# A two-layer attention and mixture-of-experts kernel: rows weighted in the expert tile, stored as pairs, and combined partly inside the second attention

## The edit

- Each routed row carries, beside its 128 features and its 8 slots for the place, 8 slots for the weight (ROW grows from 136 to 144). The weight is found while routing, from a tanh on ScalarE and four small VectorE operations (`route_tanh`, `route_weights`), instead of from Exp and a reciprocal ahead of the loop. Scatters wait for it too.
- In the loop VectorE picks place and weight together, adds the bias, multiplies the rows by their weight, and computes their product with the mixing vector, which is stored in a 129th column (OW = 132). The two rows of a token lie side by side in `placed`, so one load per batch brings both.
- The additions of AB to X and the products with `mixa`, which ran ahead of the loop in four turns, run inside the first 8 turns of the loop, 4 token tiles each.
- The combination is now sum, subtraction, gate (tanh in place of Sigmoid) and addition on VectorE and ScalarE alone, without GpSimd. In the first feed-forward only batch 0 is combined before the second attention; batch 1 is combined in its prologue, batches 2 and 3 in the steps of its first batch.
- Batch 2 of the first feed-forward has its scatters in three parts like batches 0 and 1. Tables of the second attention are loaded during the first, O and the attention's buffers lie elsewhere, and two of its small stores are issued by ScalarE. The output is stored in halves of a batch.

```diff
 MAXT = NT * P // TILE
 NTILES = 2 * MAXT + EXPERTS - 1
 DEPTH = 3
-ROW = P + EXPERTS
+ROW = P + 2 * EXPERTS
+OW = P + 4
 REGION = NT * P + TILE
 SPARE = (EXPERTS - 1) * TILE
...
             g_steps.chain(e, e.tensor_scalar(out, var, EPS, None, ALU.add))
             return e.tensor_tensor(out, out, mhalf[:, 0:out.shape[1]], ALU.pow)
-        ROUTES = [(0, 0, TPB), (1, 0, TPB), (2, 0, TPB), (3, 0, GROUP), (3, GROUP, TPB)]
         LATE = 3
+        ROUTES = [[(0, 0, TPB), (1, 0, TPB), (2, 0, TPB), (3, 0, GROUP), (3, GROUP, TPB)],
+                  [(0, 0, TPB), (1, 0, TPB), (2, 0, TPB), (3, 0, GROUP), (3, GROUP, TPB)]]
+        ROUTE_BUFFER = [[0, 0, 0, 1, 2], [0, 0, 0, 1, 2]]
+        ALL_ROUTES = [u for phase in ROUTES for u in phase]
+        ALL_BUFFERS = [n for phase in ROUTE_BUFFER for n in phase]
+        NEXT = len(ROUTES[0])
         UNIT_JOBS = {TPB: [("fx", 0), ("fx", 1), ("fa", 0), ("fa", 1), ("fa", 2), ("fc", 0)],
                      GROUP: [("fx", 0), ("fa", 0), ("fa", 1), ("fc", 0)]}
         ROUTE_BANKS = [0, 1, 2, 3, 5, 4]
         def unit_of(g):
-            return ROUTES[g % len(ROUTES)]
+            return ALL_ROUTES[g]
...
             for at, T in (("statistics", 12), ("roots", 13), ("normalise", 13), ("fx", 13), ("fa", 14), ("choose", 15), ("fc", 16), ("scatter0", 17), ("scatter1", 18),
                           ("scatter2", 19)):
                 A_ROUTE[g, at] = T + TPB * g
-        for at, T in (("statistics", 28), ("roots", 29), ("normalise", 29), ("fx", 29), ("fa", 30), ("choose", 30), ("fc", 31)):
+        for at, T in (("statistics", 28), ("roots", 29), ("normalise", 29), ("fx", 29), ("fa", 30), ("choose", 30), ("fc", 31),
+                      ("scatter0", 33), ("scatter1", 34)):
             A_ROUTE[2, at] = T
         for at, T in (("statistics", 32), ("roots", 32), ("normalise", 33), ("fx", 33), ("fa", 34), ("choose", 34), ("fc", 35)):
             A_ROUTE[3, at] = T
         def a_route(T, at):
-            return [g for g in range(LATE + 1) if A_ROUTE.get((g, at)) == T]
+            return [g for g in range(NEXT - 1) if A_ROUTE.get((g, at)) == T]
         def a_jobs(T):
...
                 for part in range(3):
                     for g in a_route(T, f"scatter{part}"):
                         scatter(e, g, part, 3)
-                if T == CHUNKS + 1:
-                    scatter(e, 2, 0, TPB)
-            for part in (1, 2):
-                scatter(e, 2, part, TPB)
-            roots(e, LATE + 1)
-            for part in range(3, TPB):
-                scatter(e, 2, part, TPB)
-            scatter(e, LATE)
+            roots(e, NEXT - 1)
+            scatter(e, 2, 2, 3)
+            scatter(e, NEXT - 2)
...
         ff = ExitStack()
         XNR3 = sb("XNR3", [P, GROUP, ROW], scope=ff)
         w2r = sb("w2r", [P, EXPERTS * FC, P], scope=ff)
+        HOT8 = sb("HOT8", [P, NTILES, EXPERTS], scope=ff)
+        BI = sb("BI", [P, EXPERTS], I32, ff)
+        filler = sb("filler", [P, 8], scope=ff)
+        O = sb("O", [P, NT, 2, OW], scope=ff)
...
-        TMP = sb("TMP", [P, TPB, P], scope=ff)
+        TMP = sb("TMP", [P, GROUP, P], scope=ff)
...
-        YG = sb("YG", [P, DEPTH, 2, P], scope=ff)
-        DT = sb("DT", [P, 2, EXPERTS], scope=ff)
-        DTF = sb("DTF", [P, 2], scope=ff)
+        YT = sb("YT", [P, 2, P], scope=ff)
+        YG = sb("YG", [P, DEPTH, 2, OW], scope=ff)
+        DT = sb("DT", [P, 2, 2, EXPERTS], scope=ff)
+        DTF = sb("DTF", [P, DEPTH, 2, 2], scope=ff)
...
-        O = sb("O", [P, 2, NT, P], scope=ff)
...
             n = size_of(g)
             if not part:
                 e.wait_ge(r_ranked, g + 1)
+                pass_wait(e)
+                e.wait_ge(r_weighted, g + 1)
                 pass_wait(e)
...
             v_steps.chain(e, e.scalar_tensor_tensor(out=lg, in0=r1, scalar=-3.0e38, in1=lg, op0=ALU.mult, op1=ALU.add))
-            one_hot(e, n, C2[:, ts], R2)
+            one_hot(e, n, C2[:, 0:n], R2)
+            if g:
+                e.wait_ge(r_tanh, g)
+            e.tensor_tensor(gap[:, 0:n], C2[:, 0:n], C1[:, 0:n], ALU.subtract).then_inc(r_gap, 1)
             e.tensor_tensor(rs, r1, r2, ALU.add).then_inc(r_hot, 1)
             e.wait_ge(r_hot, g + 1)
-            to = rows_of(g)[:, :, P:ROW]
+            to = rows_of(g)[:, :, P:P + EXPERTS]
             v_steps.chain(e, e.tensor_tensor(to, rs, every(tok[:, ts], n), ALU.mult))
-            v_steps.chain(e, e.scalar_tensor_tensor(out=to, in0=r2, scalar=float(NT * P), in1=to, op0=ALU.mult, op1=ALU.add))
-            last = size_of(g - 1) if g % len(ROUTES) else TPB
+            v_steps.chain(e, e.scalar_tensor_tensor(out=to, in0=r2, scalar=1.0, in1=to, op0=ALU.mult, op1=ALU.add))
+            last = TPB if g in (0, NEXT) else size_of(g - 1)
             v_steps.chain(e, e.tensor_copy(BASE[:, 0, :], BASE[:, last, :]))
...
+        def route_tanh(e, g):
+            n = size_of(g)
+            e.wait_ge(r_gap, g + 1)
+            if g:
+                e.wait_ge(r_weighted, g)
+            e.activation(TW[:, 0:n], gap[:, 0:n], ACT.Tanh, scale=0.5).then_inc(r_tanh, 1)
+        def route_weights(e, g):
+            n = size_of(g)
+            r1, r2, rs, rk = [m[:, 0:n, :] for m in (R1, R2, LG, RK)]
+            e.wait_ge(r_tanh, g + 1)
+            v_steps.add(e.tensor_tensor(rk, r2, r1, ALU.subtract))
+            v_steps.chain(e, e.tensor_tensor(rs, r2, r1, ALU.add))
+            v_steps.chain(e, e.scalar_tensor_tensor(out=rk, in0=rk, scalar=0.5, in1=every(TW[:, 0:n], n), op0=ALU.mult, op1=ALU.mult))
+            e.scalar_tensor_tensor(out=rows_of(g)[:, :, P + EXPERTS:ROW], in0=rs, scalar=0.5, in1=rk,
+                                   op0=ALU.mult, op1=ALU.add).then_inc(r_weighted, 1)
+            e.wait_ge(r_weighted, g + 1)
...
-                with e.Fori(0, BATCH) as i:
-                    self.oload.wait(e, i, -1)
-                    pass_wait(e)
-                    for k in range(2):
-                        e.dma_start(O[:, k, bass.ds(i * TPB, TPB), :],
-                                    placed[bass.ds(i * SEQ + k * (NT * P), SEQ), :].rearrange("(t p) d -> p t d", p=P)).then_inc(self.oload.sem, 16)
+                for i in range(BATCH):
+                    e.dma_start(O[:, i * TPB:(i + 1) * TPB, :, :].rearrange("p t k c -> p t (k c)"),
+                                placed[2 * i * SEQ:2 * (i + 1) * SEQ, :].rearrange("(t p k) c -> p t (k c)", p=P, k=2)).then_inc(self.oload[i].sem, 16)
             def gpsimd(self, e):
                 e.wait_ge(self.begin, 1)
-                self.scaled.prime(e)
-                self.differ.prime(e)
                 for g in self.routes:
                     scatter(e, g)
                 with e.Fori(0, NTILES // DEPTH) as i:
                     for k in range(DEPTH):
-                        self.yread.wait(e, i, k)
+                        self.ready.wait(e, i, k)
                         pass_wait(e)
...
+                        route_tanh(e, g)
...
                     self.hidden(e, i, DEPTH - 1)
-                with e.Fori(0, BATCH) as i:
-                    self.z.wait(e, i, 0)
-                    ts = bass.ds(i * TPB, TPB)
-                    e.activation(ZA[:, ts], ZA[:, ts], ACT.Sigmoid, bias=mixb[:, 0:1]).then_inc(self.gate.sem, 1)
+                e.activation(warm[:, :], mixh[:, :], ACT.Tanh)
+            def open_gate(self, e, i):
+                self.z.wait(e, i + 1)
+                ts = slice(i * TPB, (i + 1) * TPB)
+                e.activation(ZA[:, ts], ZA[:, ts], ACT.Tanh, bias=mixh[:, 0:1], scale=0.5).then_inc(self.gate.sem, 1)
             def jobs(self):
...
-                    ts = bass.ds(i * TPB, TPB)
-                    v_steps.add(e.tensor_tensor(X[:, ts, :], X[:, ts, :], AB[:, ts, :], ALU.add))
-                    st(e.tensor_tensor(TMP[:, :, :], AB[:, ts, :], mixa[:, None, :].to_broadcast([P, TPB, P]), ALU.mult))
-                    st(e.tensor_reduce(ZA[:, ts], TMP[:, :, :], AX.X, ALU.add))
-                v_steps.end(BATCH)
                 self.b2bank.wait(e, 2)
                 e.tensor_copy(b2all[:, :, :].rearrange("p x n -> p (x n)"), pairC[:, :]).then_inc(self.b2read.sem, 1)
                 self.b2read.wait(e, 1)
-                self.ex.wait(e, 1)
-                st(e.tensor_scalar(C1[:, :], C3[:, :], 1.0, None, ALU.add))
-                st(e.reciprocal(C1[:, :], C1[:, :]))
-                e.tensor_tensor(C2[:, :], C3[:, :], C1[:, :], ALU.mult).then_inc(self.wd.sem, 1)
-                self.wd.wait(e, 1)
-                with e.Fori(0, NTILES // DEPTH) as i:
-                    v_steps.loop(i, 2 * DEPTH)
-                    def place(k):
-                        self.load[k].wait(e, i, 0)
-                        v_steps.chain(e, e.tensor_tensor(DT[:, :, :], XG[:, k, :, P:ROW],
-                                                         HOT8[:, bass.ds(i * DEPTH + k, 1), :].to_broadcast([P, 2, EXPERTS]), ALU.mult))
```

(178 more changed lines are left out.)

125 lines of the change are left out of this document (58 added, 67 removed).

## What the kernel has to compute

```python
def _L0_ffn_ref(x, ln_g, ln_b, abel_w, abel_b, gate_w_moe, gate_b_moe, w1, b1, w2, b2, gens, mix_w, mix_b):
    B, S, D, E, K, NROT = (2, 256, 128, 8, 2, 3)
    DF = 4 * D
    EPS = 1e-05
    residual = x
    mu = jnp.mean(x, axis=-1, keepdims=True)
    var = jnp.mean((x - mu) ** 2, axis=-1, keepdims=True)
    xn = (x - mu) * jax.lax.rsqrt(var + EPS) * ln_g + ln_b
    abel = jax.nn.gelu(xn @ abel_w + abel_b, approximate=False)
    logits = xn @ gate_w_moe + gate_b_moe
    tw, ti = jax.lax.top_k(logits, K)
    tw = jax.nn.softmax(tw, axis=-1)
    onehot = (ti[..., None] == jnp.arange(E)).astype(tw.dtype)
    wdense = jnp.sum(tw[..., None] * onehot, axis=2)
    h = jax.nn.gelu(jnp.einsum('bsd,edf->besf', xn, w1) + b1[None, :, None, :], approximate=False)
    eo = jnp.einsum('besf,efd->besd', h, w2) + b2[None, :, None, :]
    moe = jnp.einsum('besd,bse->bsd', eo, wdense)
    rot = expm(gens[0])
    for i in range(1, NROT):
        rot = rot @ expm(gens[i])
    nonabel = moe @ rot
    combined = jnp.concatenate([abel, nonabel], axis=-1)
    g = jax.nn.sigmoid(combined @ mix_w + mix_b)
    return residual + abel * (1.0 - g) + nonabel * g

x = L0_attn_a_x
x = x + _L0_attn_a_ref(_layernorm(x, axis=-1), ...)
x = x + _L0_ffn_ref(_layernorm(x, axis=-1), ...)
x = x + _L0_attn_b_ref(_layernorm(x, axis=-1), ...)
x = x + _L0_ffn_ref(_layernorm(x, axis=-1), ...)
return x
```

## Where the time went without the edit

| | before |
|---|---|
| time, median of 3 runs | 1486.67 us (1486.23 to 1488.38) |
| time of the profiled execution | 1490.26 us, span 1488.3 us |
| PE (TensorE) busy | 1118.3 us, 75% |
| DVE (VectorE) busy | 705.9 us, 47% |
| ACT (ScalarE) busy | 829.9 us, 56% |
| POOL (GpSimd) busy | 443.9 us, 30% |
| first attention | 0 to about 333 us |
| first feed-forward | about 333 to 602 us, of it the combination after the loop from about 560 |
| second attention | about 602 to 1214 us |
| second feed-forward | about 1214 to 1488 us, of it the combination from about 1438 |

### One profiled run, no edit

How to read it: one execution, slowest core, us unless ns; L and a number is a source line. 1 busy time by engine, 2 the same in 40 slices (tenths; PEclk the granted TensorE clock), 3 DMA queues, 4 the chain that set the end, 5 groups by cost and what they waited for, 6 DMA issues and landing times.

```text
span 1488.3 us, 26545 instructions
## 1 busy us (share of the span) xinstructions
PE 1118.3 (75%) x8296; PEld 648.0 (44%) x8297; DVE 705.9 (47%) x2113; ACT 829.9 (56%) x1200; POOL 443.9 (30%) x404
## 2 busy tenths in 40 slices
PE   4998868752799960359899989998999863999940
PEld 2565546541688760113233223322333321887730
DVE  2777767667122216724335535553554537212226
ACT  2232221223666641059789878987899882666621
POOL 2222352537244444301001102210310512444444
PEclk9999988875899995669999999999999975999975
DMA  7000000115333323421400220022000032333333
GB/s 218 2 2 1 9 24 9 52 63 195 116 124 120 120 88 106 142 103 43 157 3 2 100 101 20 14 100 102 28 5 1 33 134 98 124 117 123 121 103 110
DMA packets 87879, 116.55 MB, mean 78 GB/s; under 512 B 14016, under 2 KB 61920, under 8 KB 86816
## 3 DMA queue, kind: packets, MB, share of 16 engines
q1 hardware_dynamic: 74112, 89.21, 17.9%
q0 software_dynamic: 9088, 19.15, 3.8%
q10 hardware_dynamic: 4576, 6.84, 1.6%
HBM read 58.38 MB, written 41.14 MB: 67 GB/s over the span
## 4 chain that ended last, share of the span: by engine, by line
PE 44%; DVE 18%; issue 12%; SPq 7%; ACT 6%; DMA 6%; POOL 4%; DVEq 1%; ACTq 0%; POOLq 0%
PE pairC L1836 13%; PE pairC L1298 4%; ACT EX L1553 4%; DMA WT<-W 3%; PE pairB L1824 3%; PE pairA L1824 3%; PE pairJ L1824 3%; POOL routed L840 2%; SPq L1017 2%; PE pairA L1288 2%; DVE PA L612 2%; SPq L1018 2%; PE pairJ L686 2%; SPq L1019 2%; ACT HT L1145 1%
## 5 line engine op out<-in xcount | busy, mean ns | idle before, releaser
L1836 PE MATMUL pairC<-EX,V9b 128*9 128x512 f32 x2048 | 277.6, 615 | 4.6 <-DVEq L1758 2.1
L1075 POOL DMA_INDIRECT placed<-YG,DTI x156 | 149.3, 957 | 227.3 <-DVE YG L1219 90.7
L1553 ACT ACTIVATE EX<-pairA 128x1024 f32<-128x1024 f32 x171 | 179.0, 1047 | 25.9 <-DVE pairA L1717 13.1
L1553 ACT ACTIVATE EX<-pairJ 128x1024 f32<-128x1024 f32 x171 | 178.8, 1046 | 25.5 <-DVE pairJ L1717 13.7
L1553 ACT ACTIVATE EX<-pairB 128x1024 f32<-128x1024 f32 x170 | 177.8, 1046 | 26.3 <-DVE pairB L1717 16.9
L840 POOL DMA_INDIRECT routed<-XNR,DI x128 | 127.8, 999 | 175.6 <-DVE DI L954 139.4
L1298 PE MATMUL pairC<-w2r,HT 128*128 x1248 | 157.1, 279 | 18.2 <-ACT HT L1145 9.6
L1298 PEld LDWEIGHTS pairC<-w2r,HT 128*128 128x128 f32 x1248 | 147.4, 192 | 34.6 <-issue 33.3
L1145 ACT ACTIVATE HT<-pairA,WT 128x256 f32<-128x256 f32 x208 | 83.6, 472 | 57.6 <-PE pairA L1288 56.9
L1288 PE MATMUL pairA<-XGT,WT 128*128 128x256 f32 x416 | 104.0, 395 | 1.7 <-ACT XGT L1108 1.7
L1219 DVE TENSOR_TENSOR YG<-pairC,b2all 128x256 f32<-128x256 f32 x78 | 33.1, 425 | 142.2 <-issue 91.4
(11 more groups left out here) (363 smaller groups left out, 2136.8 us busy)
## 6 DMA issues: line engine op xcount, KB each, us to landing
WT<-W SPq DMA_DIRECT2D x78, 258.0 KB, 2.4
XG<-routed SPq DMA_DIRECT2D x78, 136.0 KB, 2.2
O<-placed SPq DMA_DIRECT2D x16, 512.0 KB, 4.3
QB<-spreadQ SPq DMA_DIRECT2D x16, 512.0 KB, 6.3
spreadQ<-QS SPq DMA_DIRECT2D x12, 512.0 KB, 5.1
KAb<-spreadK SPq DMA_DIRECT2D x12, 512.0 KB, 5.0
spreadK<-QS SPq DMA_DIRECT2D x9, 512.0 KB, 5.1
W<-in_w_dram SPq DMA_DIRECT2D x2, 2048.0 KB, 8.4
```

The lines of the kernel that those rows point to most:

```text
L1075: e.indirect_dma_start(out=placed, out_offset=bass.IndirectOffsetOnAxis(ap=DTI[:, k, a:a + 1], axis=0), in_=YG[:, k, a, :], in_offset=None ...
L1553: e.activation(EX[:, N % 6, :], pairs3[N % 3][:, :], ACT.Exp).then_inc(b_exp, 1)
L1836: last = e.matmul(bank[6 + U % 2][PART * r:PART * r + D + 1, :], VB[:, i % 2, g, R * s + r, :], EX[:, (2 * T + r // 2) % 6, 512 * (r % 2): ...
```

## Timing with the edit

New time over old: 0.9971, so close to no change.

| | before | after |
|---|---|---|
| time, median of 16 runs each | 1485.86 us (1483.3 to 1491.3) | 1482.2 us (1479.24 to 1485.7) |
| ratio after to before, 95% interval | | 0.9971 (0.9962 to 0.998) |
| time of the profiled execution | 1490.26 us, span 1488.3 | 1480.86 us, span 1479.0 |

The change made the kernel 0.3% faster, about 4 us.

A forecast was written before the change was run, and what follows sets the result against it. Between stages a serial VectorE, GpSimd and ScalarE chain was taken to bound; in the loop TensorE, SyncE's queue and VectorE nearly fill each turn. Gains of 68 us against losses of 60 us gave 1477 us, range 1448 to 1504.

The forecast's parts named there:

- what the added work costs in a loop turn: Expert loops: 16 turns with the moved X and mixa work grow by 2 us, VectorE saturating; about 54 us over all turns.
- The weighting in a plain turn: Expert loop: three added 256-column operations, about 0.43 us each, partly covered by a 1.05 us wait, lengthen the 13.1 us turn 0.6 us.
- The number of turns: Both expert loops: the growth per turn was multiplied over 52 turns, 16 of them with moved work, giving about 54 us.
- The last combination: End of the last feed-forward: a batch takes 5.5 us instead of 9.7; with GpSimd's first product gone, 19 us less.
- a longer end of the loop: End of both expert loops: 1.5 us more, counted as a loss.
- Three batches fewer ahead of the second attention: After the first feed-forward: cheaper combination and three further batches leave the stretch before the second attention, 36 us gained.
- Batch 1 in the prologue: Second attention's serial prologue: batch 1's combination stays there but replaces a wait.
- The attentions: Both attentions: they take some 5 us of added VectorE work, counted as a loss.
- Ahead of the loops: First loop: four fewer scatters, 5 us gained; second: 16 us of VectorE work leave the path, loads limit the gain to 8 us.
- The strongest way to the other side: Expert loops, strongest slower case: VectorE chain, SyncE and scatters lock, every turn grows 2 us, 104 us, about 1515 us; slower 0.30.

## Looking back

### Why the prediction had the direction right and the loss in the loop wrong

The main cause of the measured outcome: the change gained some 70 us between the stages and gave 63 us of it back in the two expert loops. A turn went from 13.1 us to 16.3 us in the seven turns of each loop that hold the moved additions (the first turn, which also holds some, from 17.6 and 19.2 us to 22.7 and 23.9 us) and to about 14.0 us in the last four, because the added VectorE work stands in a cycle of waits: VectorE gives the place of a tile, SyncE then loads the next rows and reports an older tile as stored, and VectorE waits for this report before the next place. In the changed kernel's second loop SyncE waited 50.1 us for VectorE's places, before 15.2 us. Two runs show it. With the same additions to X and products with `mixa` moved from the end of the turn into the wait that VectorE has between the places of tiles 0 and 1, the kernel took 1442.9 us against 1482.2 us, and the long turns were gone; with the weighting left out of the tile it took 1419.4 us in a single run, and twelve turns took 161.6 us, as before the change.

- **Direction and range.** A gain was forecast, 1477 us in a range of 1448 to 1504; the median is 1482.2 us. The forecast gain was 10 us, the measured one about 4 us.
- **The step that failed: what the added work costs in a loop turn.** The prediction put 54 us on the two loops; they lost 63 us. It gave 2 us to a turn with the moved work, and such a turn grew by 3.2 us. It said that TensorE, SyncE's queue and VectorE each fill nearly the whole turn and that VectorE saturates. But VectorE was busy for 34 of 162 us in the loop before and is for 97 of 193 us after. The moved work (three operations of 0.69 us and their gaps, 2.3 us) stands between the last result and the next tile's place, and SyncE's next loads wait for that place, so all 2.3 us enter the turn, on top of the 0.9 us of the weighting. With the moved work ahead of the loop, all turns after the first took 13.8 to 14.3 us.
- **The weighting in a plain turn** was put at 0.6 us and measured 0.9 us. The durations were right (0.43 us forecast, 0.42 us in the trace), and so was the wait of 1.05 us at tile 2's place that hides part of them. What it left out stands elsewhere in the turn. The same three operations are also in the results of tiles 1 and 2, ahead of the next tile 0's place, and VectorE waited 4.35 us for SyncE at tile 1's place, which can hide work too. The three parts of a turn show it, from one place to the next, before and after without the moved work: tile 0 to tile 1 5.1 and 3.3 us, tile 1 to tile 2 3.3 and 3.8 us, tile 2 to tile 0 4.7 and 6.9 us. So the result of tile 0 added 0.5 us, those of tiles 1 and 2 added 2.2 us, and the shorter wait at tile 1 gave 1.8 us back. The Trainium skill, "VectorE: DVE Perf Modes", in its section "The TRN2 errata — SBUF-src ops pay a fixed extra latency per instruction", gives (N+151)/0.96 ns for an fp32 addition of two tensors, checked there at 512 and 2048 columns; worked out for 256 columns that is an estimate of 424 ns, and the trace agrees with 424 and 425 ns for the two products. The price of an operation was never the difficulty, its place was.
- **The number of turns was wrong, and hid the error.** The prediction counted 52 turns; the two loops have 26 together (13 each, 39 tiles). With its own prices, 16 turns at 2 us and 10 at 0.6 us make 38 us and not 54 us. A doubled count and prices that were too low nearly cancelled, and that the sum of losses came out close is luck. A correct count with the same prices would have forecast 16 us less, about 1461 us, 21 us below what was measured.
- **The last combination** was forecast to shrink from 9.7 to 5.5 us a batch and 19 us in all, less 1.5 us for a longer end of the loop. It took 5.1 us a batch, the end of the loop did not grow (from the last turn's first place to the last scatter's landing 17.1 us before, 16.1 us after), and the stretch shrank by 23.7 us.
- **Three batches fewer ahead of the second attention** were put at 36 us with the cheaper first one; the stretch shrank by 38 us. That this survives inside the attention was right: with all four batches combined before it the kernel was 12.6 us slower than the changed one, that stretch 15.2 us longer, and the exponentials only 4.4 us shorter. Batch 1 in the prologue filled a wait of 5.5 us, as forecast. The attentions were to pay 5 us; in the second the exponentials took 2.5 us more.
- **Ahead of the loops** 5 us were forecast for four scatters fewer and 8 us for VectorE work off the path; 3.0 and 6.6 us came. With the additions ahead of the loops again, in eight pieces where the kernel before had four, the two stretches were 5.6 and 11 us longer than in the changed kernel, and 2.6 and 3.7 us longer than before the change. So the gain there came with the move, which spared 17 us for the 41 us that it cost in the loops, and fewer scatters alone did not bring it.
- **The strongest way to the other side** was a cycle of VectorE, SyncE and the scatters that adds 2 us to every turn. Its first two members are what the runs showed, and the forecast used it only as the way to be slower. The scatters do not set the turn: SyncE waits up to 1.6 us for one of them once a turn (18.5 us in the second loop), but after that, in the long turn at 1280 us, another 4.3 us for VectorE's place. Its time of 1515 us does not follow from the prediction's own terms either: 104 us in place of 54 us make about 1527 us, and 26 turns at 2 us are 52 us.

What stays open: why the first turn of a loop grew by 5 us. With the additions ahead of the loop it took 19.0 us in both loops (before 19.2 and 17.6 us), so they account for 4.9 and 3.7 us of it, more than the 2.3 us of a later turn. Nor can the stretches between the loops be split to better than a few microseconds, since the profiled spans lie 9 us apart and the medians 4; that is also why their gain is given as some 70 us, where the two traces show 75 us less 2.5 us.

### What to carry to other kernels

In a pipelined loop, where the engines work on different tiles at once, an operation's price is set by what is queued behind it on its engine. Follow one whole cycle (who waits for whose place, row or buffer, back to the same instruction one turn later) and put added work into a step of it where the engine waits already: here 2.3 us of VectorE work cost 2.3 us ahead of the place of tile 0 and nothing that shows right behind it. A busy share does not tell this; what SyncE waited for, before and after, did. Count the turns from the instruction counts of the profile (x39 in one loop's window) before multiplying, as an error there can hide an error in the price.

### What the runs showed of the hardware that was not expected

ScalarE's table loads left the loop. In the groups of the second loop before the change there are two a turn:

```profile
L1108 ACT ACT_TABLE_LOAD x13 | 16.7, 1283 | 28.1 <-PE pairJ L1281 28.1
L1145 ACT ACT_TABLE_LOAD x13 | 16.7, 1283 | 7.0 <-PE pairA L1288 7.0
```

In the changed kernel's window there are none, and ScalarE's busy time in the loop fell from 108 to 82 us with as many activations a turn. The change took away the Exp that ran right ahead of the loop, so that Gelu and Identity are now the last functions ahead of it; that this is what took the loads out is argued and not shown by a run of its own. The Trainium skill, "ScalarE: Activation LUTs", in its section on table sets, lists exp and gelu as anchors of different sets and says to batch activations by set. In its section "What ACT_TABLE_LOAD costs" it gives about 1283 ns for a load, and the trace agrees with 1283 ns for each. The same section puts about 1380 ns of drain beside it, 2.66 us for a switch; here the measurement differs: between the activations around one load in the loop before (one ends at 1392.40 us, the next starts at 1394.15 us) lie 1.75 us, the load and a wait for TensorE included. With the loads gone and the weighting left out, the last four turns took 12.1 us, under the 13.1 us of before, and SyncE's wait for ScalarE's Gelu, 26.0 us in the second loop before, was 3.9 us in the changed kernel; that the loads are what held those turns at 13.1 us is argued from this and not shown by a run of its own.

TensorE's granted clock in the loops was 0.95 of full speed in the changed kernel against 0.98 and 0.99 before, and 0.98 again with the moved work in the wait. In the long turn that starts at 1263.72 us TensorE waited 1.85 us for the weights of a tile and 0.67 us more. The granted clock was 1.00 from 1268 to 1270 us and 0.50 from 1271 to 1273 us, the lower of its two levels, 1.2 GHz, and the product there took 3.46 us (from 1269.96 us) instead of the 2.05 us of another long turn. It did not set the turn: VectorE's result that reads this product started at 1274.96 us, and its wait had ended with VectorE's own instruction before it. Nor does the clock show in the length of the turns: of the seven long turns of the second loop four had a mean clock of 0.89 or 0.90 and took 16.2 to 16.4 us, three had 1.00 and took 16.2 us. What let it fall in some of them is not shown: a turn that kept 1.00 has waits of 1.62 and 0.67 us at the same point.
